# A vision transformer tower on eight cores: the k side's stacking DMAs are issued from ScalarE's queue, the q side's stay on SyncE's

## The chip, the cores and the metric

The kernel runs on the 8 cores of one Trainium2 chip. Each core works on 8 of the 64 images, all by the same program, and no core talks to another. The time is the device time of the slowest core in microseconds, and lower is better.

## What is computed

An image becomes 197 tokens of 192 features; an attention whose weights are a polynomial of the scores follows (branch a), then a second attention with softmax and an MLP (branch b):

```python
h = tok(x, W, b, class_token, pos_embed)             # patches @ W, + positions
h = h + attn(layernorm(h), ...)                      # 12 heads of 16
#   attn: s = (q * SCALE) @ k.T; a = relu(1 + s + s*s/2); a / a.sum(-1); a @ v; @ w_proj + b_proj
h = h + ffn(layernorm(h), ...)
#   ffn:  a second qkv, softmax(q @ k.T * scale) @ v, projection, then gelu(... @ w_fc1) @ w_fc2,
#         half of the images with masks that mix three widths
```

Weights and activations are fp32. Where products run in TensorE's faster fp32r format, a value is split into a high part (rounded to fp32r) and a low part (the rest), and the products of the parts are added.

## The kernel before

A core takes its 8 images as 4 pairs. For each pair `p` and branch `x` ("a" or "b") the work is cut into steps `(p, x, what, n)`. The text `MERGE` writes out by hand in which order the steps of the pairs and branches are interleaved. `Schedule` assigns them PSUM banks (eight, handed out in turn), and each engine walks the same list `plan.steps` and issues its own part of each step: `sync_step`, `scalar_step`, `vector_step`, `pool_step`, `tensor_step`. An engine executes in order; semaphores (`bank_full`, `bank_read`, `pv_done` and so on) tie them together.

The steps around the change, in the order of one branch:

- `xT`: TensorE transposes the normalized tokens, ScalarE and VectorE store the high and the low part (in branch b through `z`, lines 1077 and 1078).
- `qk` 0 to 2: TensorE computes q and k of both images, features on the partitions (line 714); ScalarE writes the high part `qk_hi` (line 1103), VectorE the low part `qk_lo` (line 1322).
- `stack`: DMAs inside SBUF place the parts of q and k for the scores in `q_st` and `k_st`: partition 4d+g holds the g-th of three parts, q as high, high, low, and k as high, low, high. One matmul over 64 partitions then gives the split product at once. Two halves `b2` (heads), two sides, three parts: 12 DMAs of 148.5 KB, each 32 partitions to every fourth partition. They wait for the last `qk_lo` and for the last score of the pair before, which reads the same tiles.
- `v`: the values, copied by ScalarE to `vt` (line 1110).
- `score` 0 to 11: TensorE reads `q_st` and `k_st` into two banks, ScalarE writes `probs` (square in branch a, exponential in b, line 1124). In branch b `max` 0 to 11 come before, the same products into VectorE's `neg_max` (line 1329), whose rows are sent back by one DMA each (`mrow`, line 855). A score or maximum waits for all six DMAs of its half on the semaphore `stack_in_{x}{b2}`; `n` below 5 reads the first half.
- `pv`, `ot`, `back`, `proj`: probabilities by values, and the projection. Then come the MLP's steps `fc1` (Gelu on ScalarE to `hid`, line 1146), `mix` or `part`, and `fc2`.

Since each tile is single, there are eight stacking steps of 12 DMAs. All of them are on SyncE's queue, which has no arithmetic; it also carries the loads of the images and weights. ScalarE's queue carries six DMAs, the first image, ahead of all its arithmetic.

Of the kernel before, what the change touches and what calls it, by code (L numbers as in the profile page):

```python
# [37 lines left out]
def branches(p):  # L38
    return 3 if SET_OF[p] == "s" else 1
# [453 lines left out]
def build(nc, I, out, out_rows):  # L493
    f32, f32r = mybir.dt.float32, mybir.dt.float32r
    ALU, ACT, AX = mybir.AluOpType, mybir.ActivationFunctionType, mybir.AxisListType
    plan = Schedule(*order(MERGE))
    with ExitStack() as ctx:
        def sb(name, shape, dt=f32):
            return ctx.enter_context(nc.sbuf_tensor(name, shape, dt))
# [30 lines left out]
        qk_hi = {x: sb(f"qk_hi_{x}", [128, 3, TP]) for x in "ab"}  # L530
        qk_lo = {x: sb(f"qk_lo_{x}", [128, 3, TP]) for x in "ab"}
        q_st = {x: sb(f"q_st_{x}", [128, 6, TP], f32r) for x in "ab"}
        k_st = {x: sb(f"k_st_{x}", [128, 6, TP], f32r) for x in "ab"}
# [5 lines left out]
        h = [sb(f"h_{s}", [T, 4, D]) for s in range(H_SLOTS)]  # L539
# [41 lines left out]
        sem = {n: ctx.enter_context(nc.semaphore(n)) for n in sorted(plan.end)}  # L581
# [3 lines left out]
        stacks_clear = ctx.enter_context(nc.semaphore("stacks_clear"))  # L585
# [164 lines left out]
        def bank(step):  # L750
            return plan.banks[step][0]
# [12 lines left out]
        def wait_full(eng, step):  # L764

            name = f"bank_full{bank(step)}"
            eng.wait_ge(sem[name], plan.upto(name, step))
            return bank(step)

        def wait_read(eng, steps):  # L770

            last = {}
            for st in sorted(steps, key=plan.pos.get):
                last[read_signal(st)] = st
            for name, st in last.items():
                eng.wait_ge(sem[name], plan.upto(name, st))
# [19 lines left out]
        def wait_xn(eng, step, i):  # L796
# [4 lines left out]
            else:  # L801
                eng.wait_ge(sem["xn_ready"], plan.upto("xn_ready", (p, x, "norm", n // 4), i + 1))

        def sync_step(sp, step):
            p, x, what, n = step
            if x == "l":
                setup_sync(sp, step)
            if what == "img" and 2 * p + n < STREAMED:
                b = 2 * p + n
                for k in range(IMG_PARTS[b]):  # L810
                    part = slice(k * DC // IMG_PARTS[b], (k + 1) * DC // IMG_PARTS[b])
                    if b == 0:
                        sp.dma_start(w_tok[:, part, :], I["w_tok"][:, part, :]).then_inc(part_in[b][k], 16)
                    else:
                        sp.dma_start(img[b][:, part, :], I["x"][b, :, part, :]).then_inc(part_in[b][k], 16)
                if b == 0:
                    sp.dma_start(ident[:, :], I["ident"]).then_inc(ident_in, 16)
            if what == "img" and 2 * p + n >= STREAMED:
                b = 2 * p + n

                if b >= IMG_SLOTS:
                    q, m = divmod(b - IMG_SLOTS, 2)
                    sp.wait_ge(sem["tok_made"], plan.upto("tok_made", (q, "a", "tok", 2 * m + 1)))
                for k in range(2):
                    part = slice(k * DC // 2, (k + 1) * DC // 2)
                    sp.dma_start(img[b % IMG_SLOTS][:, part, :], I["x"][b, :, part, :]).then_inc(sem[f"img_in{b % IMG_SLOTS}"], 16)
            if what == "out" and branches(p) == 1:

                for i in range(2):
                    sp.wait_ge(sem["rows_made"], plan.upto("rows_made", step, i + 1))  # L830
                    sp.dma_start(out_rows[p - PAIRS // 2, :, 2 * i:2 * i + 2, :], y[p][0:T, 2 * i:2 * i + 2, :])\
                        .then_inc(sem["rows_done"], 16)
            if what == "out" and branches(p) == 3:

                sp.wait_ge(sem["out_made"], plan.upto("out_made", step, 2))
                for low, high in ((0, TP), (TP, TP + TI)):
                    sp.dma_start(out[p, :, low:high], out_T[:, low:high]).then_inc(sem["out_done"], 16)
            if what == "stack":

                wait_read(sp, [(p, x, "qk", 2)])  # L840
                if p == 0:
                    sp.wait_ge(stacks_clear, 4)
                else:
                    wait_full(sp, (p - 1, x, "score", 11))
                for b2 in range(2):
                    for side, dst, kinds in ((0, q_st, "hhl"), (1, k_st, "hlh")):
                        for g, kind in enumerate(kinds):
                            src = (qk_hi if kind == "h" else qk_lo)[x]
                            r = 64 * side + 32 * b2
                            sp.dma_start(dst[x][g:128:4, 3 * b2:3 * b2 + 3, :].bitcast(f32), src[r:r + 32, :, :])\  # L850
                                .then_inc(sem[f"stack_in_{x}{b2}"], 16)
            if what == "mrow":

                wait_read(sp, [step])
                sp.dma_start(q_st["b"][63:128:64, 2 * n:2 * n + 2, :].bitcast(f32), max_rows[:, n, 0:T]).then_inc(sem["mrow_in"], 16)
# [185 lines left out]
        def scalar_step(act, step):  # L1041
            p, x, what, n = step
# [14 lines left out]
            if what == "xT" and n == 3:  # L1057

                t = wait_full(act, step)
                for i in range(2):  # L1060
                    r = slice(64 * i, 64 * i + 64)
# [20 lines left out]
            if what == "norm":  # L1082
                k = (x, n)
                src = y[p] if k == ("b", 1) else h[p]
# [8 lines left out]
            if what == "qk":  # L1093
                t = wait_full(act, step)
                if p == 0 and n == 0:
                    act.wait_ge(scale_made, 2)
                if p and n == 0:

                    act.wait_ge(sem[f"stack_in_{x}1"], plan.upto(f"stack_in_{x}1", (p - 1, x, "stack", 0)))
                    act.wait_ge(sem[f"stack_in_{x}0"], plan.upto(f"stack_in_{x}0", (p - 1, x, "stack", 0)))  # L1100
                    if x == "b":
                        act.wait_ge(sem["mrow_in"], plan.upto("mrow_in", (p - 1, "b", "mrow", 2)))
                nc.scalar.activation(qk_hi[x][:, n, :].bitcast(f32r), psum[:, t, 0:TP], ACT.Identity, scale=q_scale[:, 0:1])\
                    .then_inc(sem["qk_hi_ready"], 1)
            if what == "v":
                t = wait_full(act, step)
                if p == 0:

                    act.wait_ge(constants_made, 3)
                nc.scalar.activation(vt[x][:, 2 * n:2 * n + 2, 0:HEADS * VW].rearrange("p u (h d) -> p u h d", h=HEADS)[:, :, :, 0:HD],  # L1110
                                     psum[0:T, t, 0:2 * D].rearrange("p (u h d) -> p u h d", u=2, h=HEADS),
                                     ACT.Identity).then_inc(sem[f"bank_read{t}"], 1)
# [411 lines left out]
```

## Time and profile before

| | |
|---|---|
| median of 3 runs | 278.83 us (277.32 to 294.02) |
| the profiled execution, own time | 277.07 us |
| its span, first to last instruction, core 7 (the slowest) | 275.3 us |
| spans of the eight cores | 269.6 to 275.3 us |
| busy: TensorE, its weight loads, VectorE, ScalarE, GpSimd | 256.9, 206.6, 208.8, 194.4, 63.9 us |
| stacking DMAs | 96, 148.5 KB each |

PE is TensorE, DVE VectorE, ACT ScalarE, POOL GpSimd, SP SyncE; SPq and ACTq are DMA issues on the queues of SyncE and ScalarE. Issues of DMAs are not counted as busy time. In a timeline a row gives the start, the length of what is merged in it, the engine, the line, what is written from what, the count, and in brackets the idle time before and who ended it. The highest of the three times stands apart from the other two; the comparisons of this text are with the median.

### The profile page before, as it was taken

The page shows a single profiled execution, that of the slowest core. Times are in us where ns is not written, and L with a number is a line of the kernel's source. Part 1 is how long each engine was busy: PE and PEld are TensorE (multiplying, and loading weights), DVE is VectorE, ACT ScalarE, POOL GpSimd, SP SyncE. Part 2 cuts the span into 40 slices and gives each one's busy share as a digit, 9 for nine tenths or more (in the row PEclk, how much of TensorE's full clock was granted, in tenths as well). Part 3 has the DMA queues.
Part 4 walks back from the last instruction along what each step waited for, and adds up shares of the span by engine and source line. Part 5 has one row for each costly group of instructions (what it writes and reads, how often), then busy time and mean ns, then how long its engine had stood idle before and what let it go on. Part 6 is the DMA issues. An engine that isn't in the chain of part 4 may idle for free.

```text
span 275.3 us, 7292 instructions; the slowest of 8 cores (269.6 to 275.3 us)
## 1 busy us (share of the span) xinstructions
PE 256.9 (93%) x2768; PEld 206.6 (75%) x2768; DVE 208.8 (76%) x515; ACT 194.4 (71%) x335; POOL 63.9 (23%) x54
## 2 busy tenths in 40 slices
PE   4979989999999999999999988999999999999895
PEld 3979966897896768886778866686665585769894
DVE  6088899683657997899997599658779676795862
ACT  1016488699858698967988998656787889945620
POOL 9012321204601273000854057000220001202100
PEclk9999999999999999999999998569996899999999
DMA  6987781450388160884000450004600010000111
GB/s 136 276 257 254 194 238 32 103 166 2 55 209 230 44 203 4 190 208 138 3 4 1 110 159 4 1 3 94 175 3 1 3 48 0 2 0 2 44 48 44
DMA packets 11920, 25.41 MB, mean 92 GB/s; under 512 B 3175, under 2 KB 6510, under 8 KB 11886
## 3 DMA queue, kind: packets, MB, share of 16 engines
q1 hardware_dynamic: 11022, 24.33, 32.7%
q10 hardware_dynamic: 864, 0.61, 1.1%
q8 instruction: 23, 0.38, 0.5%
q14 instruction: 11, 0.09, 0.1%
HBM read 9.02 MB, written 1.22 MB: 37 GB/s over the span
## 4 chain that ended last, share of the span: by engine, by line
PE 46%; DVE 19%; ACT 13%; issue 8%; SPq 6%; DMA 6%; POOL 2%; ACTq 0%; DVEq 0%
PE psum L714 27%; SPq L850 6%; ACT probs L1124 4%; PE psum L879 3%; ACT xn L1089 3%; PE psum L922 3%; PE psum L911 3%; DMA img<-in_x 2%; DMA k_st_b<-qk_hi_b 2%; PE psum L941 2%; PE psum L741 2%; DVE neg_max L1329 2%; PE psum L864 2%; PE psum L1005 2%; DVE stats_b L1262 1%
## 5 line engine op out<-in xcount | busy, mean ns | idle before, releaser
L1124 ACT ACTIVATE probs<-psum 99x792 f32<-99x792 f32 x96 | 73.9, 832 | 10.8 <-PE psum L714 10.2
L1329 DVE TENSOR_REDUCE neg_max<-psum 99x4 f32<-99x788 f32 x48 | 45.1, 972 | 6.5 <-PE psum L714 6.4
L1174 POOL TENSOR_TENSOR rstd_b<-ve_b,neg_half 99x8 f32<-99x8 f32 (+1 forms) x8 | 10.7, 1336 | 121.7 <-DVE ve_b L1280 121.7
L1146 ACT ACTIVATE hid<-psum,bias_fc 128x396 f32<-128x396 f32 x48 | 26.4, 593 | 14.0 <-PE psum L714 13.0
L714 PE MATMUL psum<-probs,vt_b 99*32 99x198 f32 (+1 forms) x384 | 22.1, 368 | 0.2 <-ACT probs L1124 0.2
L714 PE MATMUL psum<-probs,vt_a 99*32 99x198 f32 (+1 forms) x384 | 20.7, 336 | 0.7 <-ACT probs L1124 0.6
L714 PE MATMUL psum<-k_st_b,q_st_b 63*99 63x198 f32 x192 | 18.7, 286 | 1.8 <-DMA k_st_b<-qk_hi_b 1.4
L911 PE MATMUL psum<-w_fc_l,img_high 128*99 128x192 f32 x120 | 17.3, 256 | 2.1 <-DVE img_low L1252 2.1
L714 PE MATMUL psum<-q_st_b,k_st_b 64*99 64x198 f32 x192 | 17.3, 288 | 2.0 <-ACT probs L1124 1.0
L714 PEld LDWEIGHTS psum<-q_st_b,k_st_b 64*99 64x99 f32 x192 | 12.0, 170 | 9.2 <-issue 5.0
L922 PE MATMUL psum<-w_tok,img 128*99 128x192 f32 x72 | 14.9, 378 | 4.1 <-DMA w_tok<-in_w_tok 4.1
L714 PE MATMUL psum<-q_st_a,k_st_a 64*99 64x198 f32 x192 | 16.4, 275 | 1.4 <-issue 1.0
L714 PEld LDWEIGHTS psum<-k_st_b,q_st_b 63*99 63x99 f32 x192 | 12.4, 168 | 6.9 <-issue 3.7
L922 PEld LDWEIGHTS psum<-w_tok,img 128*99 128x99 f32 x72 | 13.5, 195 | 5.2 <-DMA w_tok<-in_w_tok 4.8
L714 PEld LDWEIGHTS psum<-q_st_a,k_st_a 64*99 64x99 f32 x192 | 11.1, 161 | 8.3 <-issue 6.4
L911 PEld LDWEIGHTS psum<-w_fc_l,img_high 128*99 128x99 f32 x120 | 15.3, 164 | 2.8 <-DVE img_low L1252 2.4
L714 PEld LDWEIGHTS psum<-probs,vt_b 99*32 99x32 f32 (+1 forms) x384 | 11.9, 119 | 6.1 <-issue 0.8
L1056 ACT ACTIVATE img_high<-img 128x1188 fp32r<-128x1188 f32 x5 | 6.0, 1191 | 13.7 <-DMA img<-in_x 13.6
L911 PE MATMUL psum<-w_fc_l,img_low 128*99 128x192 f32 x60 | 15.1, 252 | 0.0
L879 PE MATMUL psum<-w_fc_l,hid_l 128*99 128x192 f32 x144 | 14.3, 253 | 0.9 <-DVE hid_l L1380 0.9
L879 PEld LDWEIGHTS psum<-w_fc_l,hid_l 128*99 128x99 f32 x144 | 14.0, 164 | 1.4 <-DVE hid_l L1380 1.2
L714 PEld LDWEIGHTS psum<-probs,vt_a 99*32 99x32 f32 (+1 forms) x384 | 10.7, 109 | 5.4 <-issue 2.2
(145 smaller groups left out, 594.6 us busy)
## 6 DMA issues: line engine op xcount, KB each, us to landing
img<-in_x SPq DMA_DIRECT2D x14, 297.0 KB, 5.4
q_st_a<-qk_hi_a SPq DMA_DIRECT2D x16, 148.5 KB, 2.8
k_st_a<-qk_hi_a SPq DMA_DIRECT2D x16, 148.5 KB, 3.1
q_st_b<-qk_hi_b SPq DMA_DIRECT2D x16, 148.5 KB, 3.0
k_st_b<-qk_hi_b SPq DMA_DIRECT2D x16, 148.5 KB, 3.1
q_st_a<-qk_lo_a SPq DMA_DIRECT2D x8, 148.5 KB, 3.1
k_st_a<-qk_lo_a SPq DMA_DIRECT2D x8, 148.5 KB, 3.0
q_st_b<-qk_lo_b SPq DMA_DIRECT2D x8, 148.5 KB, 3.0
```

What stands on the lines that cost most here:

```text
L714: return nc.tensor.matmul(dst, lhs, rhs, start=first, stop=last)
L741: ins = nc.tensor.matmul(dst, w[low:high, k, col:col + 128], xT[s][low:high, c, :], start=False, stop=j == 2, skip_group_check=True)
L850: sp.dma_start(dst[x][g:128:4, 3 * b2:3 * b2 + 3, :].bitcast(f32), src[r:r + 32, :, :])\
L879: ins = nc.tensor.matmul(psum[0:T, t + tt // 2, tt % 2 * D:tt % 2 * D + D], hid_l[:, m % 3, a, tt * T:(tt + 1) * T], w_fc2_l[:, k, m, :], ...
L911: ins = nc.tensor.matmul(psum[0:T, t, u * D:(u + 1) * D], split[a][:, c, u * T:(u + 1) * T], w_fc2_l[:, k, c, :], start=u == 0 and c == 0 ...
L922: ins = nc.tensor.matmul(psum[0:T, t, i * D:(i + 1) * D], img[b][:, c, i * T:(i + 1) * T], w_tok[:, c, :], start=i == 0 and c == 0, stop=c ...
L1056: nc.scalar.activation(img_high[b % 2][:, :, :], img[b % IMG_SLOTS][:, :, :], ACT.Identity).then_inc(sem["cut_high"], 1)
L1089: ins = nc.scalar.activation(xn[s][:, tt, :], src[0:T, tt, :], ACT.Identity, scale=rstd[k][:, 1, tt:tt + 1], bias=shift[k][:, tt:tt + 1])
L1124: nc.scalar.activation(probs[0:T, 2 * (w % 2) + n % 2, :, :], psum[0:T, t:t + 2, 0:TP], func, bias=bias)\
L1146: ins = nc.scalar.activation(hid[:, k, :], psum[:, t, 0:TP], ACT.Gelu, bias=bias_fc1[:, n % 6:n % 6 + 1])
L1174: nc.gpsimd.tensor_tensor(rstd[k][:, first:2, :], ve[k][:, first:2, :], neg_half[:, 4 * first:8].rearrange("p (a b) -> p a b", b=4), ALU.p ...
L1329: nc.vector.tensor_reduce(dst, src, AX.X, ALU.max, negate=True).then_inc(sem[f"bank_read{t}"], 1)
```

## The change

The loop over the sides is taken out of `sync_step` into a helper `stack_side`, which issues the six DMAs of one side on the engine it is given. `sync_step` calls it for the q side. `scalar_step` gets a branch for `stack` with the same waits, and issues the k side. Count, size, destinations and semaphores of the DMAs are what they were. The calls in ScalarE's program stand where the list of steps has `stack`.

```diff
--- before.py
+++ after.py
@@ -801,6 +801,15 @@
             else:
                 eng.wait_ge(sem["xn_ready"], plan.upto("xn_ready", (p, x, "norm", n // 4), i + 1))
 
+        def stack_side(eng, x, side, dst, kinds):
+
+            for b2 in range(2):
+                for g, kind in enumerate(kinds):
+                    src = (qk_hi if kind == "h" else qk_lo)[x]
+                    r = 64 * side + 32 * b2
+                    eng.dma_start(dst[x][g:128:4, 3 * b2:3 * b2 + 3, :].bitcast(f32), src[r:r + 32, :, :])\
+                        .then_inc(sem[f"stack_in_{x}{b2}"], 16)
+
         def sync_step(sp, step):
             p, x, what, n = step
             if x == "l":
@@ -842,13 +851,7 @@
                     sp.wait_ge(stacks_clear, 4)
                 else:
                     wait_full(sp, (p - 1, x, "score", 11))
-                for b2 in range(2):
-                    for side, dst, kinds in ((0, q_st, "hhl"), (1, k_st, "hlh")):
-                        for g, kind in enumerate(kinds):
-                            src = (qk_hi if kind == "h" else qk_lo)[x]
-                            r = 64 * side + 32 * b2
-                            sp.dma_start(dst[x][g:128:4, 3 * b2:3 * b2 + 3, :].bitcast(f32), src[r:r + 32, :, :])\
-                                .then_inc(sem[f"stack_in_{x}{b2}"], 16)
+                stack_side(sp, x, 0, q_st, "hhl")
             if what == "mrow":
 
                 wait_read(sp, [step])
@@ -1102,6 +1105,14 @@
                         act.wait_ge(sem["mrow_in"], plan.upto("mrow_in", (p - 1, "b", "mrow", 2)))
                 nc.scalar.activation(qk_hi[x][:, n, :].bitcast(f32r), psum[:, t, 0:TP], ACT.Identity, scale=q_scale[:, 0:1])\
                     .then_inc(sem["qk_hi_ready"], 1)
+            if what == "stack":
+
+                wait_read(act, [(p, x, "qk", 2)])
+                if p == 0:
+                    act.wait_ge(stacks_clear, 4)
+                else:
+                    wait_full(act, (p - 1, x, "score", 11))
+                stack_side(act, x, 1, k_st, "hlh")
             if what == "v":
                 t = wait_full(act, step)
                 if p == 0:
```

Two places of ScalarE's program show what stands there now. The first is the stacking step of pair 2, branch a; `z` and `xT` with `affine` are branch b of pair 0, whose q and k come next. Before:

```order
L1103 ACTIVATE qk_hi_a<-psum,q_scale 128x396 [waits bank_full1]
L1077 ACTIVATE z<-psum,affine 128x396 [waits setup_in_affine,bank_full7]
L1078 ACTIVATE xT<-psum,affine 128x396
L1077 ACTIVATE z<-psum,affine 64x396 [waits bank_full4]
L1078 ACTIVATE xT<-psum,affine 64x396
L1110 ACTIVATE vt_a<-psum 99x2x12x16 [waits bank_full2]
```

The same place of ScalarE's program after:

```order
L1106 ACTIVATE qk_hi_a<-psum,q_scale 128x396 [waits bank_full1]
L810 DMA k_st_a<-qk_hi_a 32x1188 [waits bank_full4,bank_read1]
L810 DMA k_st_a<-qk_lo_a 32x1188
L810 DMA k_st_a<-qk_hi_a 32x1188 x2
L810 DMA k_st_a<-qk_lo_a 32x1188
L810 DMA k_st_a<-qk_hi_a 32x1188
L1080 ACTIVATE z<-psum,affine 128x396 [waits setup_in_affine,bank_full7]
L1081 ACTIVATE xT<-psum,affine 128x396
L1080 ACTIVATE z<-psum,affine 64x396 [waits bank_full4]
L1081 ACTIVATE xT<-psum,affine 64x396
L1121 ACTIVATE vt_a<-psum 99x2x12x16 [waits bank_full2]
```

Six DMAs, and a wait for VectorE's last `qk_lo` (`bank_read1`) and for the last score before (`bank_full4`), have come between `qk_hi` and the `z` of the other branch.

The second place is the stacking step of pair 2, branch b, in ScalarE's program; `hid` are Gelus of pair 0's MLP and `oT_b` is pair 1. Before:

```order
L1146 ACT_TABLE_LOAD [waits setup_done]
L1146 ACTIVATE hid<-psum,bias_fc 128x396 [waits bank_full2]
L1139 ACTIVATE oT_b<-psum 128x396 [waits pv_done]
L1146 ACTIVATE hid<-psum,bias_fc 128x396 [waits setup_done,bank_full3]
L1146 ACTIVATE hid<-psum,bias_fc 128x396 [waits setup_done,bank_full6]
L1110 ACTIVATE vt_b<-psum 99x2x12x16 [waits bank_full7]
```

The same place of ScalarE's program after:

```order
L1150 ACTIVATE oT_b<-psum 128x396 [waits pv_done]
L1157 ACTIVATE hid<-psum,bias_fc 128x396 [waits setup_done,bank_full3]
L1157 ACTIVATE hid<-psum,bias_fc 128x396 [waits setup_done,bank_full6]
L810 DMA k_st_b<-qk_hi_b 32x1188 [waits bank_full2,bank_read7]
L810 DMA k_st_b<-qk_lo_b 32x1188
L810 DMA k_st_b<-qk_hi_b 32x1188 x2
L810 DMA k_st_b<-qk_lo_b 32x1188
L810 DMA k_st_b<-qk_hi_b 32x1188
L1121 ACTIVATE vt_b<-psum 99x2x12x16 [waits bank_full7]
```

The six DMAs of the k side stand behind the three Gelus and ahead of `vt_b`.

## Rows read from the trace of the kernel before

**Rows 1.** The page, part 1: busy us, share of the span, instructions.

```profile
PE 256.9 (93%) x2768; PEld 206.6 (75%) x2768; DVE 208.8 (76%) x515; ACT 194.4 (71%) x335; POOL 63.9 (23%) x54
```

**Rows 2.** The page, part 4: shares of the chain by engine.

```profile
PE 46%; DVE 19%; ACT 13%; issue 8%; SPq 6%; DMA 6%; POOL 2%; ACTq 0%; DVEq 0%
```

**Rows 3.** The stacking DMAs, L850, core 7: issue ns, who waited, landing.

```profile
L850 SPq DMA_DIRECT2D k_st_b<-qk_lo_b x8: 579/588/1237, 83.5 to 195.2; - x8
...
  PE psum L714: 1.6, 5
...
DMA to landing us min/median/max: 2.6/3.0/5.3
```

**Rows 4.** Timeline of SyncE's queue, start and us: first and last DMA of b0, and b2.

```profile
81.08 1.13 SPq L850 DMA_DIRECT2D q_st_b<-qk_hi_b  x2
...
88.70 0.58 SPq L850 DMA_DIRECT2D k_st_b<-qk_hi_b  x1
...
156.76 0.58 SPq L850 DMA_DIRECT2D k_st_b<-qk_hi_b  x1
```

**Rows 5.** Busy time in ten us from each stacking step, a0 to b3 in program order.

```profile
core 7: us, PE busy (x) PEld busy (x) DVE busy (x) ACT busy (x) POOL busy (x), PEclk, DMA share, GB/s
35.00:45.00 10.00, 8.90 (x100) 6.60 (x98) 9.79 (x21) 8.34 (x14) 1.94 (x2) 1.00 0.67 174
52.70:62.70 10.00, 10.00 (x127) 9.08 (x125) 8.18 (x23) 7.08 (x13) 1.83 (x1) 1.00 0.63 169
71.80:81.80 10.00, 9.78 (x95) 9.51 (x94) 7.44 (x23) 6.72 (x11) 1.53 (x1) 1.00 0.69 166
84.20:94.20 10.00, 9.35 (x125) 7.35 (x121) 8.52 (x18) 7.35 (x15) 2.26 (x2) 1.00 0.52 148
110.50:120.50 10.00, 9.70 (x128) 7.74 (x127) 9.25 (x16) 9.24 (x19) 0.00 (x0) 1.00 0.80 197
118.60:128.60 10.00, 9.61 (x142) 7.62 (x138) 9.32 (x25) 6.79 (x11) 0.00 (x0) 1.00 0.78 204
160.40:170.40 10.00, 8.92 (x86) 7.15 (x85) 9.77 (x28) 9.37 (x18) 9.15 (x7) 1.00 0.24 65
192.10:202.10 10.00, 9.59 (x107) 6.54 (x100) 7.49 (x22) 6.57 (x14) 3.00 (x3) 1.00 0.51 141
sum 80.00, PE 75.85 PEld 61.58 DVE 69.76 ACT 61.46 POOL 19.71; mean PE 9.48 PEld 7.70 DVE 8.72 ACT 7.68 POOL 2.46
```

**Rows 6.** Timeline of the first microseconds, SyncE's queue and ScalarE.

```profile
0.75 2.80 SPq L813 DMA_DIRECT2D w_tok<-in_w_tok  x6
...
0.74 2.79 ACTq L1049 DMA_DIRECT2D img<-in_x  x6
3.56 1.28 ACT L1056 ACT_TABLE_LOAD   x1 [3.56 <-issue]
```

**Rows 7.** Timeline rows at the steps a1, a2, b2 and b3.

```profile
54.66 0.49 ACT L1110 ACTIVATE vt_a<-psum 99x384 f32<-99x384 f32 x1 [1.96 <-PE psum L714]
...
74.51 0.56 DVE L1314 TENSOR_TENSOR xT<-z,xT 64x396 fp32r<-64x396 f32 x1 [0.15 <-ACT xT L1078]
...
75.54 2.97 PE L714 MATMUL psum<-xT,w_in_b 128*128 128x396 f32 x15
...
159.44 1.08 ACT L1146 ACTIVATE hid<-psum,bias_fc 128x396 f32<-128x396 f32 x2
...
160.26 0.61 PE L714 MATMUL psum<-k_st_b,q_st_b 63*99 63x198 f32 x8 [0.53 <-DMA k_st_b<-qk_hi_b]
...
193.64 0.49 ACT L1110 ACTIVATE vt_b<-psum 99x384 f32<-99x384 f32 x1 [1.53 <-PE psum L714]
...
195.73 0.63 PE L714 MATMUL psum<-k_st_b,q_st_b 63*99 63x198 f32 x8 [0.28 <-DMA k_st_b<-qk_hi_b]
```

**Rows 8.** Span and mean granted clock of two of the eight cores.

```profile
core 1: 269.6 us, clock 1.000
...
core 7: 275.3 us, clock 0.963
```

## The prediction

> **What bounds the kernel now.** I read the busy times first. TensorE works 93% of the span, VectorE 76% and ScalarE 71% [rows 1]. The kernel is one fixed order of steps on five engines, passing eight PSUM banks between them, so what matters is whether TensorE has to stand still for somebody. It hardly does: over eight stretches of 10 us, which begin where this change would bring the k side's DMAs to ScalarE, TensorE is idle 80.0 - 75.85 = 4.15 us in all, ScalarE 80.0 - 61.46 = 18.54 us [rows 5]. The chain of what ended last says the same: TensorE 46%, and SyncE's queue 6%, which is the part this change goes at, with 6% for DMA [rows 2]. The chain only follows back what came last, so 6% is no price. The price of late stacking is in the list of those who waited for it: TensorE, 5 times, 1.6 us in all [rows 3]. That is all that earlier stacking can take away directly.
>
> I call the eight stacking steps a0, a1, a2, b0, a3, b1, b2, b3 in the order of the program (branch and pair).
>
> **What is removed.** One stacking step is 12 DMAs on SyncE's queue, from 81.08 to 88.70 + 0.58 = 89.28 us at b0, that is 8.2 us; the twelve stand 0.62 us apart (a median of 0.59 us for one issue and a small gap), and one or two of them take longer [rows 3, 4]. After the change SyncE issues six, some 3.7 us (6 x 0.62). The q side of a step's first half is issued when it was, that of the second half 1.9 us (3 x 0.62) earlier; the k side would be 1.9 and 3.7 us earlier if ScalarE were free at that moment. A score or maximum reads both sides, and so gains only if the k side is early. Gain, at most: the 1.6 us that TensorE waited. I take 1.6.
>
> **What is added.** ScalarE executes in order, so the six issues stand in front of its arithmetic. That they hold it up is seen at the start of this kernel: six DMAs on ScalarE's own queue run from 0.74 to 3.53 us, and its first other instruction begins at 3.56 us [rows 6]. They were 99 KB each and took 0.47 us; the stacking DMAs are of the form that takes 0.59 us on SyncE [rows 3], and I take that with the gap, 0.62 us. Per step 6 x 0.62 = 3.73 us, eight steps 29.8 us. Both queues issued side by side at the start, six each, in 2.80 and 2.79 us [rows 6], so I expect neither to slow the other's issues.
>
> How much of the 29.8 us reaches the end has two bounds. (1) ScalarE's idle time in the 10 us behind each step takes up what it can: 3.73 less 1.66, 2.92, 3.28, 2.65, 0.76, 3.21, 0.63 and 3.43 leaves 2.1 + 0.8 + 0.4 + 1.1 + 3.0 + 0.5 + 3.1 + 0.3 = 11.3 us. (2) Only TensorE's idle time takes anything up, since ScalarE's pauses are mostly waits for TensorE, which move along when TensorE is late: 29.8 - 4.15 = 25.7 us [rows 5].
>
> Which is nearer is read place by place.
> - At a2 the DMAs come directly before the two z/xT pairs of pair 0's branch b, which VectorE's subtraction follows. TensorE began the fifteen matmuls of b0's qk, which read their result, at 75.54 us without a pause before [rows 7]. VectorE's subtraction, which waited for the last xT, lies between and ended at 74.51 + 0.56 = 75.07 us [rows 7]. So there is about half a microsecond of slack for a 3.7 us shift: TensorE stands still for some 3.3 us, as in the second bound.
> - At a1 and b3 ScalarE stands idle 1.96 and 1.53 us just where the DMAs come [rows 7], so about 1 us or a little more is left. This is the first.
> - b0, a3 and b1 come between exponentials or squares that free banks for TensorE's next scores; they are between the two.
>
> I take the middle, (11.3 + 25.7) / 2 = 18.5 us.
>
> **The k side comes late at b2.** SyncE could run ahead of ScalarE: at b2 its queue was ready at once, and issued the third k DMA of the first half at 156.76 us; TensorE's first maximum of the step started at 160.26 us, when that had landed, so 3.4 us later [rows 4, 7]. Now the k side stands behind three Gelus, the last two of which end at 159.44 + 1.08 = 160.5 us [rows 7]. The third k DMA starts at 160.5 + 1.25 = 161.8 us and, by the median landing of 3.0 us [rows 3], TensorE's maximum at 164.8 at the earliest, 4.3 to 4.5 us late instead of the 3.1 of the first bound: 1.2 us more. Who waits: TensorE in order, so everything behind it, and VectorE's maxima.
>
> **Sum**, against the profiled execution's own time of 277.1 us (span 275.3): 277.1 + 18.5 + 1.2 - 1.6 = 295.2 us. The median of the three runs is 278.8, within 0.6% of it, so I leave the sum as it is: **295 us**, 5.8% over the median.
>
> **What a rule makes of it.** The rows show SyncE issuing at 0.62 us a piece while each piece lands after 3.0 us [rows 3, 4]; the issue pitch, not the landing, is what stretches a step to 8 us. The Trainium skill (Perfetto Trace Analysis, DMA Optimizations) says that balancing DMAs over the engines that can issue them may help where an engine's sequencer is solid with descriptor generation. By that rule this change is a gain; what it would give here is the first rival. The Trainium skill (DMA: Bandwidth & Descriptors, Issuing engines are not separate DMA queues) says that starting DMAs from several engines saves only the sequencer's time for issuing, as they run on the same 16 engines. What that would do here is the third rival.
>
> **Rivals.**
> - **Faster, by half the queue's share of the chain.** SyncE's queue has 6% of the chain, about 16.5 us; if the steps' length really sets the chain, half of that goes: 277.1 - 8.3 = 268.8 us. It decides if ScalarE issues in its pauses and the scores then start earlier. For: at b2 and b3 TensorE does wait for a k DMA [rows 7]. Against: the waits sum to 1.6 us, and TensorE's 93% leaves nowhere to start earlier. 4%.
> - **ScalarE's idle time takes up everything.** It is idle 29% of the span, 81 us, against 29.8 us. If the steps around give, under 7 us remain, 278 to 284 us. For: a1, b3. Against: the idle time near the steps is 18.5 us, not 81 [rows 5], and bound (1) already spends it once; it needs the pauses further on too, and those are waits for TensorE. 9%.
> - **The transfers bind, and ScalarE is held in its issues.** One queue at 0.62 us for 148.5 KB already moves about 245 GB/s; in the stretches of a3 and b1 the DMA engines were 0.80 and 0.78 busy at 197 and 204 GB/s, in part with the stack [rows 5]. Two queues would ask for double. If the issues then take twice as long, ScalarE is held another 29.8 us, for which no pause is left near the steps: at least 24 us more, 319 us. For: single issues of SyncE already took 1.2 us, as the longest of k_st_b<-qk_lo_b did [rows 3]. Against: the start, where both queues issued side by side at full pace [rows 6]. 10%.
> - **The k side is no earlier than before** because its place in ScalarE's order is behind other work. That is so at b2 by 5 us, and it is in my sum; were it so at all eight, with a landing like b2's, the sum would be 8 x 4.3 - 1.6 = 33 us, 310 us. The rows of the other steps place the DMAs within a microsecond or two of where SyncE had the k side. 4%.
>
> **How the numbers follow.** My case: 73%, from bound (1) to bound (2): 277.1 + 11.3 + 1.2 - 1.6 = 288.0 to 277.1 + 25.7 + 1.2 - 1.6 = 302.4. To this comes TensorE's clock. It was granted 1.000 on a core with a span of 269.6 us and 0.963 on the one with 275.3 [rows 8]; a mean between the two levels of 1.2 and 2.4 GHz. The slowest core can lose that once more, or not at all: 5.7 us either way. That reaches to 282 and 308; I go down to 280, which takes in most of the second rival, and so hold about 80%. Two per cent is about what a measurement of this kernel can tell from no change: below 273.3 us 4%, up to 284.4 us 9%, above 87%.
>
> **What the changed profile would show.** Six DMA issues on ScalarE's queue at each step, 0.6 us apart, and the arithmetic behind them later by 3 to 4 us; TensorE's busy share down from 93% to about 87%, with waits for ScalarE's z/xT at a2 and for probs at b0, a3 and b1; no wait of TensorE for a q DMA; TensorE's first maximum of b2 waiting for a k DMA issued from ScalarE. I am wrong if ScalarE's issues take clearly less or more than 0.6 us, if its arithmetic goes on beside them, or if TensorE's idle time grows by less than 10 us.

## The result and the profile after

The changed kernel took 316.9 us (median of four runs, 315.56 to 319.49), the kernel before beside it 278.45 us: a ratio of 1.140 (1.132 to 1.148), some 39 us slower. The forecast was 295 us, with 308 as the upper end. It was wrong.

The page of the changed kernel, slowest core (core 4, span 314.5 us, own time 316.35 us), part 1 and the engines' shares of part 4:

```profile
PE 274.3 (87%) x2768; PEld 221.5 (70%) x2768; DVE 210.2 (67%) x515; ACT 194.2 (62%) x335; POOL 63.9 (20%) x54
...
PE 49%; DVE 14%; ACT 13%; issue 8%; DMA 7%; ACTq 7%; POOL 1%; SPq 0%; DVEq 0%
```

Beside [rows 1, 2]: every engine but TensorE does the same work in the same busy time. TensorE's grew from 256.9 to 274.3 us with the same 2768 matmuls, and the span by 39 us. SyncE's queue has gone from the chain, and ScalarE's queue stands in its place with 7%.

The stacking DMAs in that trace (issue lengths in ns, minimum, median and maximum; who waited, in us and times; landing):

```profile
L810 SPq DMA_DIRECT2D q_st_a<-qk_hi_a x16: 472/597/1520, 32.5 to 135.9; - x16
L810 ACTq DMA_DIRECT2D k_st_a<-qk_hi_a x16: 477/740/1593, 36.1 to 136.1; - x16
...
L810 ACTq DMA_DIRECT2D k_st_b<-qk_hi_b x16: 477/624/1102, 98.7 to 233.2; - x16
...
L810 ACTq DMA_DIRECT2D k_st_a<-qk_lo_a x8: 617/947/1237, 36.7 to 134.9; - x8
...
L810 ACTq DMA_DIRECT2D k_st_b<-qk_lo_b x8: 615/792/1788, 99.2 to 232.6; - x8
...
  PE psum L714: 6.2, 2
DMA to landing us min/median/max: 2.6/3.8/5.4
```

An issue on ScalarE takes 0.74 to 0.95 us in three of the four groups by the medians, and 0.62 us in the fourth, where SyncE took 0.59 before, and landing went from 3.0 to 3.8 us [rows 3]. TensorE still waits for stacking, now 6.2 us against 1.6.

I read the steps on core 0, whose span went from 270.9 to 310.8 us. ScalarE at a2, with its queue (the bracket is ScalarE's idle time before the row):

```profile
75.96 1.54 ACT L1106 ACTIVATE qk_hi_a<-psum,q_scale 128x396 fp32r<-128x396 f32 x3
78.31 0.50 ACTq L810 DMA_DIRECT2D k_st_a<-qk_hi_a  x1
78.84 0.99 ACTq L810 DMA_DIRECT2D k_st_a<-qk_lo_a  x1
79.86 1.82 ACTq L810 DMA_DIRECT2D k_st_a<-qk_hi_a  x2
81.72 1.16 ACTq L810 DMA_DIRECT2D k_st_a<-qk_lo_a  x1
82.90 0.94 ACTq L810 DMA_DIRECT2D k_st_a<-qk_hi_a  x1
83.95 0.68 ACT L1080 ACTIVATE z<-psum,affine 128x396 f32<-128x396 f32 x1 [6.45 <-issue]
```

The six issues take 78.31 to 83.84, 5.5 us instead of 3.7, and `z` comes behind all of them. The other seven steps look alike: the issue spans of all eight are 4.1 to 5.8 us, 41.4 us in sum. ScalarE's own gap ahead of the first instruction behind the six is 3.67, 3.70, 6.45, 3.84, 4.05, 5.54, 2.25 and 4.77 us from a0 to b3 in program order, 34.3 us in all; below I call this its **stand**. It is less than 41.4 because an issue may begin while arithmetic ahead of it is still running. And some 4 us of it were there already: in the trace of the kernel before, on the same core, ScalarE is idle 1.97, 0.34, 0.48 and 1.54 us ahead of the same instructions at a1, a2, b1 and b3.

TensorE on the same core, the row behind its longest pause at each step:

```profile
42.00 1.26 PE L714 MATMUL psum<-q_st_a,k_st_a 64*99 64x198 f32 x12 [3.23 <-DMA k_st_a<-qk_hi_a]
64.41 0.42 PE L714 MATMUL psum<-q_st_a,k_st_a 64*99 64x198 f32 x4 [1.09 <-DVE xT L1328]
87.03 4.24 PE L714 MATMUL psum<-xT,w_in_b 128*128 128x396 f32 x15 [5.51 <-issue]
101.73 0.66 PE L714 MATMUL psum<-q_st_a,k_st_a 64*99 64x198 f32 x4 [3.58 <-DVE xT L1328]
134.01 0.47 PE L714 MATMUL psum<-q_st_b,k_st_b 64*99 64x198 f32 x4 [2.79 <-ACT xT L1081]
148.72 2.66 PE L1008 MATMUL psum<-ident,oT_b 114*99 114x114 f32 x12 [3.84 <-ACT oT_b L1150]
193.46 0.99 PE L714 MATMUL psum<-k_st_b,q_st_b 63*99 63x198 f32 x8 [3.36 <-DMA k_st_b<-qk_hi_b]
231.16 0.61 PE L714 MATMUL psum<-k_st_b,q_st_b 63*99 63x198 f32 x8 [2.01 <-ACT vt_b L1121]
```

One pause for each step, 25.4 us together, at a place that waits for ScalarE's arithmetic, directly or through VectorE (six), or for the k side itself (a0 and b2). The fifteen matmuls at 87.03 took 4.24 us; before they took 2.97 [rows 7]. That is the clock. Three of eight stretches of 10 us that begin behind the k side's issues (same columns as [rows 5]; a1, a2 and b0), with the sum over all eight:

```profile
62.00:72.00 10.00, 8.69 (x130) 6.54 (x131) 7.52 (x22) 9.37 (x15) 0.56 (x1) 1.00 0.12 40
84.00:94.00 10.00, 6.97 (x47) 6.76 (x48) 5.46 (x17) 6.29 (x11) 0.00 (x0) 0.83 0.23 66
99.00:109.00 10.00, 7.15 (x66) 5.51 (x68) 5.16 (x10) 5.53 (x10) 0.00 (x0) 0.66 0.29 81
...
sum 80.00, PE 59.67 PEld 47.45 DVE 47.53 ACT 54.88 POOL 11.16; mean PE 7.46 PEld 5.93 DVE 5.94 ACT 6.86 POOL 1.39
```

TensorE is idle 20.3 us in these. The eight stretches that begin with each step's first k issue, as those of before did, sum on this core to

```profile
sum 80.00, PE 53.74 PEld 45.19 DVE 45.48 ACT 40.34 POOL 14.10; mean PE 6.72 PEld 5.65 DVE 5.68 ACT 5.04 POOL 1.76
```

that is 26.3 us of idle time for TensorE, where it was 4.15 us before. Ahead of a1's stretch it stood 1.09 us and the granted clock stayed at 1.00; after the long stands at a2 and b0 it was 0.83 and 0.66, a mixture of the levels 1.2 and 2.4 GHz. Over the whole span the cores were granted 0.900 to 0.920, where [rows 8] have 0.963 and 1.000.

### The profile page after: what moved, and what is told of

It is laid out like the page before. It is cut to its first block, busy times and chain, and to the rows that moved or that the text cites. A ratio compares the mean times of both kernels' runs of the same rounds, so it can differ in the third digit from the quotient of the medians.

```text
span 314.5 us, 7300 instructions; the slowest of 8 cores (308.2 to 314.5 us)
## 1 busy us (share of the span) xinstructions
PE 274.3 (87%) x2768; PEld 221.5 (70%) x2768; DVE 210.2 (67%) x515; ACT 194.2 (62%) x335; POOL 63.9 (20%) x54
## 4 chain that ended last, share of the span: by engine, by line
PE 49%; DVE 14%; ACT 13%; issue 8%; DMA 7%; ACTq 7%; POOL 1%; SPq 0%; DVEq 0%
PE psum L714 31%; ACTq L810 6%; DMA img<-in_x 4%; PE psum L914 4%; ACT probs L1135 4%; DVE neg_max L1340 3%; PE psum L882 3%; PE psum L1008 3%; ACT xn L1092 2%; PE psum L741 2%; DMA k_st_a<-qk_hi_a 2%; PE psum L944 1%; PE psum L867 1%; PE psum L925 1%; ACT hid L1157 1%
## 5 line engine op out<-in xcount | busy, mean ns | idle before, releaser
L714 PE MATMUL psum<-q_st_a,k_st_a 64*99 64x198 f32 x192 | 18.0, 297 | 7.2 <-DVE xT L1328 3.5
L714 PEld LDWEIGHTS psum<-q_st_a,k_st_a 64*99 64x99 f32 x192 | 12.4, 178 | 15.0 <-issue 10.0
L714 PE MATMUL psum<-probs,vt_a 99*32 99x198 f32 (+1 forms) x384 | 22.4, 357 | 0.6 <-ACT probs L1135 0.4
L714 PE MATMUL psum<-xT,w_in_b 128*128 128x396 f32 x60 | 16.6, 445 | 5.3 <-issue 5.3
L714 PEld LDWEIGHTS psum<-k_st_b,q_st_b 63*99 63x99 f32 x192 | 13.7, 192 | 10.0 <-issue 8.2
L714 PE MATMUL psum<-probs,vt_b 99*32 99x198 f32 (+1 forms) x384 | 20.5, 348 | 0.2 <-ACT probs L1135 0.2
L914 PE MATMUL psum<-w_fc_l,img_high 128*99 128x192 f32 x120 | 18.5, 267 | 1.9 <-DVE img_low L1263 1.9
L925 PE MATMUL psum<-w_tok,img 128*99 128x192 f32 x72 | 16.4, 395 | 4.3 <-DMA img<-in_x 4.2
L714 PEld LDWEIGHTS psum<-xT,w_in_b 128*128 128x128 f32 x60 | 14.8, 259 | 5.6 <-issue 5.6
L1325 DVE TENSOR_TENSOR xT<-z,xT 128x396 fp32r<-128x396 f32 (+1 forms) x16 | 9.1, 568 | 12.5 <-ACT xT L1081 12.2
L1080 ACT ACTIVATE z<-psum,affine 128x396 f32<-128x396 f32 (+1 forms) x16 | 10.8, 678 | 10.7 <-issue 10.1
## 6 DMA issues: line engine op xcount, KB each, us to landing
q_st_a<-qk_hi_a SPq DMA_DIRECT2D x16, 148.5 KB, 3.5
k_st_a<-qk_hi_a ACTq DMA_DIRECT2D x16, 148.5 KB, 4.2
q_st_b<-qk_hi_b SPq DMA_DIRECT2D x16, 148.5 KB, 3.0
k_st_b<-qk_hi_b ACTq DMA_DIRECT2D x16, 148.5 KB, 3.3
q_st_a<-qk_lo_a SPq DMA_DIRECT2D x8, 148.5 KB, 3.9
k_st_a<-qk_lo_a ACTq DMA_DIRECT2D x8, 148.5 KB, 4.2
q_st_b<-qk_lo_b SPq DMA_DIRECT2D x8, 148.5 KB, 3.6
```

The lines of the kernel that those rows point to most:

```text
L714: return nc.tensor.matmul(dst, lhs, rhs, start=first, stop=last)
L914: ins = nc.tensor.matmul(psum[0:T, t, u * D:(u + 1) * D], split[a][:, c, u * T:(u + 1) * T], w_fc2_l[:, k, c, :], start=u == 0 and c == 0 ...
L925: ins = nc.tensor.matmul(psum[0:T, t, i * D:(i + 1) * D], img[b][:, c, i * T:(i + 1) * T], w_tok[:, c, :], start=i == 0 and c == 0, stop=c ...
L1080: nc.scalar.activation(z[0:rows, n % 2, :], psum[0:rows, t, 0:TP], ACT.Identity, scale=gain, bias=offset)
L1325: nc.vector.tensor_tensor(low, z[0:rows, n % 2, :], high, ALU.subtract).then_inc(sem["xT_ready"], 1)
```

## The experiments

All ratios are to the kernel before, run beside each; "+x us" is (ratio - 1) times the median of those runs (277.6 to 278.7 us). Eleven kernels were run.

### Are the waits enough?

The waits stay in ScalarE's program, all 96 DMAs go back to SyncE.

```diff
             if what == "stack":
                 wait_read(act, [(p, x, "qk", 2)])
...
                     wait_full(act, (p - 1, x, "score", 11))
-                stack_side(act, x, 1, k_st, "hlh")
```

> All 96 stacking DMAs are on SyncE's queue again, in the order of before; ScalarE keeps only the waits that the change put ahead of its DMAs (the last qk_lo and the last score of the pair before). Theory (ScalarE is held by issuing the DMAs): the waits are nearly always met, so the time is that of before, 276 to 281 us. Rival (what costs is that ScalarE now waits in order for VectorE and TensorE): clearly above 285 us, with ScalarE idle at a2 and b1 for longer than 2 us.

277.79 us, ratio 0.997 (0.993 to 1.002). The page's first row is that of before within noise:

```profile
PE 256.3 (93%) x2768; PEld 205.5 (74%) x2768; DVE 209.0 (76%) x515; ACT 194.5 (70%) x335; POOL 64.9 (23%) x54
```

The waits cost nothing. Everything is in the issues and what follows from them.

### ScalarE held by arithmetic, no DMA moved

All DMAs on SyncE, and in place of the k side 14 small activations into a scratch row.

```diff
+HOLD = 14
...
-                stack_side(act, x, 1, k_st, "hlh")
+                for _ in range(HOLD):
+                    if held[0] >= 2:
+                        act.wait_ge(idle_done, held[0] - 1)
+                    nc.scalar.activation(idle[:, held[0] % 2, :], ident[0:1, :], ACT.Identity)                        .then_inc(idle_done, 1)
+                    held[0] += 1
```

> All stacking DMAs on SyncE's queue; where ScalarE issued the k side it now computes 14 small Identity activations on a scratch row, about 5 us a step, with the same waits. No DMA of ScalarE, no doubled rate of transfers, k side as early as before. Theory (the hold alone makes the time, whatever ScalarE does in it): 310 to 323 us, with TensorE standing still at the same places and its mean clock near 0.92. Rival (the k side that comes late, or the two queues' transfers in each other's way, make a good part): below 300 us.

298.85 us, ratio 1.074 (1.069 to 1.080), +20.7 us. That is in the rival's range, but the expectation had mis-sized the hold: ScalarE's timeline at a2 on core 0 shows

```profile
77.01 2.91 ACT L1131 ACTIVATE idle<-ident 1x128 f32<-1x128 f32 x14 [0.81 <-DVE qk_lo_a L1350]
```

2.9 us a step and not 5. The eight holds together are 23.2 us, and 20.7 of them reach the end. So I ran 24 activations, to match the issues:

> As e2_hold, but with 24 of the small activations a step instead of 14. The 14 turned out to hold ScalarE for 2.9 us a step (23.2 us in all), not 5, and cost 20.7 us; 24 should hold it for 5.0 us, what the six DMA issues took in the changed kernel. Theory (the hold alone makes the time): 311 to 321 us. Rival (a part of the changed kernel's 39 us comes from the k side's later landing and from the transfers of two queues, which took 3.8 us to land instead of 3.0): 300 to 310 us.

321.0 us, ratio 1.157 (1.151 to 1.164), +43.7 us, the upper end of the theory's range. The held time is the busy time of that one line in the whole span (columns: ScalarE busy, clock, DMA share, GB/s):

```profile
0.00:318.60 318.60, 39.22 (x192) 0.90 0.30 80
```

With no DMA on ScalarE, 39.2 us of hold gave 43.7 us, TensorE stood 4.67 us at a2 on core 0 (5.51 with the DMAs), and the clock fell to 0.90 as well. This hold is larger than the change's stand of 34.3 us. On a straight line between the two holds, 34.3 us cost 20.7 + 11.1/16.0 x 23.0 = 36.7 us, an estimate from these two runs. So a held ScalarE alone makes nearly all of the 39 us, and little is left for the traffic of two queues and a late k side.

A small dose, six activations a step, was to show whether the first part is absorbed:

> As e2_hold with 6 small activations a step instead of 14 or 24: ScalarE is held 0.2 us a piece, 1.2 to 1.3 us a step, 10 us in all. Holds of 23.2 and 39.7 us cost 20.7 and 43.7 us. Theory (ScalarE has next to no slack at these places; what holds it passes to the end about one for one): 8 to 11 us, 286 to 289 us. Rival (the first one or two microseconds a step are taken up by its pauses, and the loss begins above): 277 to 281 us.

282.54 us, ratio 1.015 (1.011 to 1.020), +4.2 us, between the two expectations.

```profile
0.00:279.80 279.80, 10.39 (x48) 0.96 0.34 91
```

Of 10.4 us held, 6 are absorbed; of the next 12.8 nothing (+16.5 us); the next 16.0 add 23.0. The absorption is 6.2 / 8 = 0.8 us a step, and beyond it the price is over one for one.

### Are the longer issues a matter of bytes?

The changed kernel, each stacking DMA with a third of its bytes. Two thirds of q's and k's stacks are left out.

```diff
-                    eng.dma_start(dst[x][g:128:4, 3 * b2:3 * b2 + 3, :].bitcast(f32), src[r:r + 32, :, :])\
+                    eng.dma_start(dst[x][g:128:4, 3 * b2:3 * b2 + 1, :].bitcast(f32), src[r:r + 32, 0:1, :])\
```

> The changed kernel, but each stacking DMA, on both queues, moves one of the three column blocks (49.5 KB instead of 148.5), so scores are computed from incomplete stacks and the output is not the reference's; count and rows of the DMAs are the same. The issues on ScalarE took 5.0 us a step instead of 3.7. Theory (they are held because the transfers of both queues fill the DMA engines): the issues come down to 0.6 us or less, a step to 3.7 us or less, and the time to 300 to 307 us. Rival (two queues that issue side by side slow each other by the issuing itself): still 5 us a step and 312 to 318 us.

297.56 us, ratio 1.067 (1.059 to 1.075), +18.7 us. Its stacking DMAs:

```profile
L810 ACTq DMA_DIRECT2D k_st_a<-qk_hi_a x16: 477/602/754, 34.1 to 125.6; - x16
...
DMA to landing us min/median/max: 1.8/2.0/4.8
```

Both queues still issue side by side, and an issue is at 0.60 us. What makes it 0.74 and 0.95 us are the bytes of two queues under way at once. On core 0 the issue spans sum to 31.0 us instead of 41.4 and ScalarE's stands to 23.9 us instead of 34.3, and 20 of the 39 us are gone, a little more than the theory had. Some of that may be the shorter landing; this run doesn't part the two, but the hold of 23.2 us gave +20.7, so the stand alone is about enough. At nearly the issue length of the forecast (31.0 against 29.8 us), then, the change costs 18.7 us, and the forecast's terms had added up to 18.1.

### One place, and two mild ones

The k side from ScalarE only at a2; and, by the same edit, only at a1 and b3, where I had seen ScalarE idle.

```diff
-            if what == "stack":
+            if what == "stack" and (p, x) in ((2, "a"),):
...
+                if (p, x) in ((2, "a"),):
+                    stack_side(sp, x, 0, q_st, "hhl")
+                else:
+                    for b2 in range(2):
+                        stack_half(sp, x, b2, 0, q_st, "hhl")
+                        stack_half(sp, x, b2, 1, k_st, "hlh")
```

> One part alone: the k side is issued from ScalarE only at a2 (pair 2, branch a), where its DMAs stand ahead of the z and xT that the next qk of TensorE needs; the other seven steps are as before. Theory (each step costs its own stand of TensorE, 5.5 us at a2, plus a piece at the lower clock): 282 to 286 us. Rival (a single stand is caught up within the 190 us that follow): 277 to 280 us.

284.28 us, ratio 1.024 (1.017 to 1.031), +6.6 us for this one step. ScalarE and then TensorE on core 0:

```profile
79.11 0.68 ACT L1092 ACTIVATE z<-psum,affine 128x396 f32<-128x396 f32 x1 [6.76 <-issue]
```

```profile
82.20 5.29 PE L714 MATMUL psum<-xT,w_in_b 128*128 128x396 f32 x15 [5.83 <-issue]
```

ScalarE stands 6.8 us, TensorE 5.8, and its next fifteen matmuls take 5.29 us instead of 2.97. Stand and slower matmuls are 8.1 us, of which 6.6 reach the end (the interval of the ratio is 4.7 to 8.5 us). The theory had 282 to 286 us.

> The k side is issued from ScalarE only at a1 and b3, the two steps where ScalarE stood idle 1.96 and 1.53 us just where the DMAs come. Theory (a hold of 5 us less the idle time in place, and a stand of TensorE of 1.1 and 2.0 us as in the changed kernel): 280 to 283 us. Rival (the doubled rate of issuing gives something back where ScalarE is idle anyway): 276 to 279 us.

282.07 us (281.61 to 283.27), 4.4 us over the kernel before in the medians, without an interval, for stands of 3.7 and 4.8 us. Here about half is absorbed. These three steps account for 11 of the 39 us; if the steps add up, the other five (a0, b0, a3, b1, b2), with 19.4 us of stand, make the other 28. They were not run by themselves, so that is not shown.

### Better places for the k side

At a2 the six issues go behind the two `z`/`xT` pairs, and at b0, a3, b1 and b2 to places where I thought ScalarE was less urgent.

```diff
+        K_AFTER = {(2, "a"): (0, "b", "xT", 1), (0, "b"): (1, "a", "xT", 3), (3, "a"): (3, "a", "v", 1),
+                   (1, "b"): (0, "b", "ot", 2), (2, "b"): (0, "b", "xT", 4)}
+        K_STEPS = {K_AFTER.get((p, x), (p, x, "stack", 0)): (p, x) for p in range(PAIRS) for x in "ab"}
...
                     scalar_step(act, step)
+                    stack_k(act, step)
```

> The changed kernel with the same 48 DMAs on ScalarE, but at five steps placed elsewhere in its order: at a2 behind the two z/xT pairs, at b0 behind the copies of xT, at a3 behind the two v copies, at b1 behind oT, and at b2 ahead of the Gelus (earlier, where SyncE issued them). Theory (what is paid is the stand of TensorE for what lies directly behind the DMAs, not the length of ScalarE's hold as such): the stands of 5.5, 3.6, 2.8, 3.8 and 3.4 us shrink by more than half, 295 to 306 us. Rival (ScalarE's own work is the bound, so a hold of 40 us costs the same wherever it lies): 313 to 320 us.

309.8 us, ratio 1.116 (1.107 to 1.124), +32.1 us: between the theory's range and the rival's. ScalarE at a2, core 0:

```profile
76.91 0.50 ACTq L810 DMA_DIRECT2D k_st_a<-qk_hi_a  x1
77.02 0.68 ACT L1081 ACTIVATE xT<-psum,affine 128x396 fp32r<-128x396 f32 x1
77.44 0.99 ACTq L810 DMA_DIRECT2D k_st_a<-qk_lo_a  x1
77.58 0.67 ACT L1080 ACTIVATE z<-psum,affine 64x396 f32<-64x396 f32 x1
...
82.31 0.50 ACT L1113 ACTIVATE vt_a<-psum 99x384 f32<-99x384 f32 x1 [3.49 <-issue]
```

Here the issues stand behind the pairs in the program, and their first two begin while the pairs run, the second even before the `z` at 77.58 that stands ahead of it. TensorE's stand of 5.51 us is gone, and the fifteen matmuls are as fast as before the change (the first row below). At the other places I moved the issues to there was no such room; the worst three rows are

```profile
79.89 2.97 PE L714 MATMUL psum<-xT,w_in_b 128*128 128x396 f32 x15
...
127.88 0.65 PE L714 MATMUL psum<-q_st_b,k_st_b 64*99 64x198 f32 x4 [3.36 <-ACT probs L1127]
142.18 2.03 PE L1008 MATMUL psum<-ident,oT_b 114*99 114x114 f32 x9 [4.62 <-ACT probs L1127]
185.54 0.67 PE L739 MATMUL psum<-x_mid,w_mid 96*128 96x396 f32 x1 [3.62 <-ACT hid L1149]
```

Its ScalarE stands sum to 32.1 us, 2.2 less than in the change, and 7 of the 39 us are gone. The place matters at a2; the sum still goes mostly by the length of the stands.

### The clock

The changed kernel with 85 more matmuls in TensorE's pauses at a0, a2 (two places), b1 and b2. They write a bank that the next step overwrites.

```diff
+        FILL = {(0, "a", "score", 0): (15, None), (0, "b", "qk", 0): (24, None), (2, "a", "score", 6): (15, 5),
+                 (0, "b", "back", 0): (16, None), (2, "b", "max", 0): (15, None)}
...
+            if step in FILL:
...
+                for _ in range(count):
+                    nc.tensor.matmul(psum[:, at, 0:TP], w_in["a"][:, 0, 0:128], w_in["a"][:, 0, 0:TP], start=True, stop=True)
```

> The changed kernel, with matmuls that write scratch results into a bank ahead of their real use, put where TensorE stood still: 15 before the first score of a0, 24 before b0's qk at a2, 15 before score 6 of a2 (b0's DMAs), 16 before the first back of pair 0 branch b (b1's), 15 before the first maximum of b2, about 0.2 us each. They add no wait. Theory (each stand of TensorE is followed by a stretch at the lower clock, and these make 12 to 15 us of the 40): the mean clock rises from 0.91 to 0.96 or more and the time falls to 304 to 312 us. Rival (the lower clock costs nothing, since TensorE then waits for others anyway): 315 to 320 us.

313.68 us, ratio 1.131 (1.125 to 1.138), +36.5 us: only some 3 us better, between the two expectations. At a2 on core 0 the added matmuls did what they were for:

```profile
80.99 4.63 PE L913 MATMUL psum<-w_in_a 128*128 128x396 f32 x24
86.46 2.94 PE L714 MATMUL psum<-xT,w_in_b 128*128 128x396 f32 x15 [0.84 <-issue]
```

The fifteen matmuls are back at 2.94 us. At b1 they did not fill the pause. They stood behind the same wait and ran after it:

```profile
145.86 5.62 PE L913 MATMUL psum<-w_in_a 128*128 128x396 f32 x16 [3.97 <-ACT oT_b L1161]
151.30 1.35 PE L1019 MATMUL psum<-ident,oT_b 114*99 114x114 f32 x12
```

From the end of the wait to the end of the twelve matmuls on `oT_b` it is 6.8 us here and 2.7 us in the changed kernel, so this place took back up to 4.1 us. The granted clock is 0.940 to 0.967 over the cores. Over the whole span, all lines and then the added line alone (columns as in [rows 5], the second without the engines that don't work on it):

```profile
0.00:307.40 307.40, 272.75 (x2853) 221.46 (x2853) 209.46 (x515) 193.75 (x335) 64.86 (x54) 0.97 0.30 83
...
0.00:307.40 307.40, 19.02 (x85) 17.45 (x85) 0.97 0.30 83
```

TensorE's own work is 272.75 - 19.02 = 253.7 us, 15.1 less than the 268.8 of the changed kernel on that core, but the span is only 3.4 shorter. With the 4.1 us of b1 added it would be 7.5 at most, an estimate from these rows. So at least half of the time that the faster matmuls saved went into longer waits. What the clock gives back here is some 3 to 8 of the 39 us, not the 15 by which TensorE's own work differs. That work is still 2.9 us above the 250.8 us of the kernel before on that core, so a little of the clock's part may be missing.

### A third queue: GpSimd

The k side from GpSimd's queue, with semaphores of its own, at all eight steps and then at b0, b2 and b3 alone, the steps with a first maximum behind them.

```diff
+K_POOL = ((0, "b"), (2, "b"), (3, "b"))
...
+            if what == "stack" and (p, x) in K_POOL:
+                wait_read(pool, [(p, x, "qk", 2)])
...
+                stack_side(pool, x, 1, k_st, "hlh")
```

> The k side of all eight steps is issued from GpSimd's queue, on semaphores of its own, the q side from SyncE's. ScalarE issues nothing. GpSimd is busy 23% of the span, but it computes rstd, for which VectorE and ScalarE wait, and its DMAs stand ahead of that at a1, a2 and a3. Theory (what hurts is the engine with the least slack being held): 276 to 284 us. Rival (GpSimd's issues take over 1 us each and land late, so that the scores wait): above 285 us.

303.17 us, ratio 1.085 (1.077 to 1.093), +23.6 us.

> The k side comes from GpSimd's queue at b0, b2 and b3 only, the steps at which TensorE waited for a k DMA before (0.36 and 0.24, 0.53, 0.28 us on the slowest core); the other five steps are as before. Theory (earlier stacking is worth no more than the 1.6 us that TensorE waited, and halving the queue's length gives those back): 275.5 to 278 us, not to be told from before. Rival (GpSimd lands later than SyncE): 279 us or more.

300.54 us, ratio 1.077 (1.071 to 1.083), +21.5 us: these three steps make nearly all of it. The theories of both runs had ended near the kernel before, and fell; the times are in the rivals' ranges. The late k side was right in the rivals, the slow issues were not: they are short, 0.53 us by the median. GpSimd at b2, core 0, and below it TensorE:

```profile
165.70 1.65 POOL L1202 TENSOR_TENSOR rstd_b<-ve_b,neg_half 99x8 f32<-99x8 f32 x1 [9.79 <-DVE ve_b L1308]
167.30 0.64 POOL L821 DMA_DIRECT2D k_st_b<-qk_hi_b  x1
```

```profile
91.05 0.43 PE L716 MATMUL psum<-k_st_b,q_st_b 63*99 63x198 f32 x4 [3.59 <-DMA k_st_b<-qk_hi_b]
...
171.88 0.98 PE L716 MATMUL psum<-k_st_b,q_st_b 63*99 63x198 f32 x8 [7.50 <-DMA k_st_b<-qk_hi_b]
...
210.29 0.66 PE L716 MATMUL psum<-k_st_b,q_st_b 63*99 63x198 f32 x8 [3.56 <-DMA k_st_b<-qk_hi_b]
```

GpSimd is busy a quarter of the time, but its program is in order too. Behind `rstd_b`, which waited 9.8 us for VectorE, the k side starts at 167.30, when SyncE had begun the q side at 157.67. TensorE stands 14.7 us at the three steps; the other 7 us of the 21.5 are not parted, and the granted clock was 0.914 to 0.947 over the cores. This is the last rival's mechanism (the k side late because of its place in an engine's order), and here it is the main part of the loss.

## Why the prediction was wrong

**The sum of the runs on ScalarE.** ScalarE's stand (core 0) or hold (busy time of its line on the profiled core) against the time added. A stand contains pauses that were there before, some 4 us where all eight steps count; a hold does not.

| kernel | ScalarE stood or was held, us | added, us |
|---|---|---|
| waits only | 0 | -0.8 |
| 6 activations | 10.4 | 4.2 |
| a2 alone | 6.8 | 6.6 |
| a1 and b3 | 8.4 | 4.4 |
| a third of the bytes | 23.9 | 18.7 |
| 14 activations | 23.2 | 20.7 |
| better places | 32.1 | 32.1 |
| the change | 34.3 | 39.0 |
| 24 activations | 39.2 | 43.7 |

- **The waits, the removed stall and SyncE's shorter step** were right in kind: waits free, SyncE gone from the chain. The 1.6 us gain didn't come, since TensorE's waits for stacking grew to 6.2 us.
- **Failed first: 0.62 us for an issue, 29.8 us in all, since "I expect neither to slow the other's issues".** I took the start of the kernel [rows 6], where the queues issued DMAs of 96 and 99 KB side by side, as evidence for 148.5 KB ones. The medians are 0.62 to 0.95 us and the issues 41.4 us in all. The run with a third of the bytes brings them to 0.60 and takes 20 of the 39 us away. Of the terms that were off this is the largest. It is the third rival's mechanism at some 40% of its price: it had another 29.8 us of issues, and 11.6 came. Its 319 us was the nearest of all my figures, but partly for another reason.
- **Failed second: "I take the middle" between the two bounds.** With 41.4 us of issues in place of 29.8, the middle gives 277.1 + 30.0 + 1.2 - 1.6 = 306.7 us and bound (2) 277.1 + 37.2 + 1.2 - 1.6 = 313.9, against 316.4 measured. The middle let ScalarE's idle time absorb a good part. But ScalarE's pauses are mostly waits for TensorE, and TensorE had 4.15 us in those stretches; the second bound was the nearer reading. The holds say so without any DMA: 20.7 us came of 23.2, and 43.7 of 39.2. On the line between them a hold of 29.8 us costs about 30 us, an estimate, and not 18.5.
- **Two errors that cancel.** The run with a third of the bytes had 31.0 us of issues and cost 18.7 us, where my terms add up to 18.1. That looks like the middle, but is luck: 7 us of its issues ran beside arithmetic ahead of them, which my sum didn't have, and the stand of 23.9 us that was left passed at 78%. The same overlap is 7 us in the change. With its stand of 34.3 us in place of the 41.4 us of issues, bound (2) gives 277.1 + (34.3 - 4.15) + 1.2 - 1.6 = 306.9 us, and 9.5 us lie beyond what I had called a bound. A standing TensorE can make ScalarE and VectorE, which wait for it, late in turn; that this is what the rest consists of is argued and not shown.
- **By place.** At a2 the mechanism was right (I had 3.3 us, TensorE stood 5.51, with the longer issues), and a2 alone cost 6.6. At a1 and b3 I had 1.1 us left for the two by the first bound; 4.4 came, about half of the stand. At b0, a3 and b1 TensorE stood 3.58, 2.79 and 3.84 us, and waited for `xT` and `oT_b` there, not for `probs` as I had written.
- **The late k side at b2** came: TensorE waited 3.36 us there. That it waited 3.23 us for a k DMA at a0 wasn't in the sum. The order of events at b2 was other than I wrote. ScalarE's rows there:

```profile
189.02 0.48 ACTq L810 DMA_DIRECT2D k_st_b<-qk_hi_b  x1
...
189.83 1.07 ACT L1157 ACTIVATE hid<-psum,bias_fc 128x396 f32<-128x396 f32 x2
```

  The first issue begins before the last two Gelus, and not after their end as in my sum.
- **"TensorE's busy share down to about 87%"** reads 87%, but not for my reason: its busy time grew by 17 us at the lower clock, and its idle time by 22.
- **The clock** I took as 5.7 us either way. It fell on every core, to 0.900 to 0.920. The matmuls in TensorE's pauses gave back 3 us, and up to 8 if those at b1 had not come behind the pause: about the size of my term, but a loss and not a scatter to both sides.
- **What stays open.** How the last 2.5 us (over bound (2) with the issues) to 9.5 us (with the stand) divide between the lower clock, the longer landing and the knock-on to the other engines. The 24 activations, which move no DMA, also cost 4.5 us more than they hold, so the landing isn't needed for it. The 3 to 8 us of the clock could be most of it; no run parts it from the knock-on.

The Trainium skill (Perfetto Trace Analysis, DMA Optimizations) says that balancing DMAs over the engines that can issue them may help where the generation of descriptors is the bottleneck and the issuing engine looks busy with it. SyncE was that for the 8 us of a step [rows 4], but with 96 x 0.59 = 57 us of 275 not over the span, and TensorE waited only 1.6 us for it, so the condition is at best half met here. The runs show no gain: ScalarE's queue gave 1.140, GpSimd's 1.085. The Trainium skill (DMA: Bandwidth & Descriptors, Issuing engines are not separate DMA queues) says that issuing from several engines at once saves the sequencer's time only, as all run on the same 16 DMA engines. The trace agrees: landing went from 3.0 to 3.8 us with two queues.

## What to carry to other kernels

Before moving a DMA to an engine that computes, multiply its issues by their length, measured with as many bytes under way as there will be, and read who waits for the instruction behind them; if the bound engine has no idle time there, count the whole hold, whatever share of the span the engine is idle. An idle share of 29% absorbed 6 of the first 10 us held here, and nothing after. A queue of an in-order engine is only as early as the instruction ahead of it, and that held for GpSimd, too, at 23% busy. A busy loop in place of the DMAs, without moving any and as long as the issues will be, prices the hold in one run (14 activations were too few here: 2.9 us a step where the issues took 5).

## What the runs showed of the hardware

- On ScalarE the length of an issue depends on the bytes under way: 0.60 us with 49.5 KB each, 0.62 to 0.95 us by the medians with 148.5 KB while SyncE issued as many. On GpSimd it was 0.53 us by the medians of all four groups with 148.5 KB (the run with all eight steps), also at a1, a2 and a3, where SyncE issued at the same time; there SyncE's own issues grew, to 2.1 us for a single one.
- ScalarE's issues begin while activations ahead of them still run (189.02 beside the first Gelu, and 77.44 even before the `z` of 77.58), but the activations behind them wait for the last issue.
- After a TensorE stand of 5.8 us, fifteen matmuls took 5.29 us instead of 2.97; with the pause filled by other matmuls they took 2.94.
